# Low parts of the attention outputs computed by GpSimd in two operations in place of one VectorE operation

### What is the reference?

```python
def _L0_attn_ref(x, Wq, bq, Wk, bk, Wv, bv, Wo, bo):
    Q = proj(Wq, bq); K = proj(Wk, bk); V = proj(Wv, bv)      # 16 heads of 64
    logits = jnp.einsum('bhqd,bhkd->bhqk', Q, K) / scale
    attn = jnp.sin(OMEGA_0 * logits)
    out = jnp.einsum('bhqk,bhkd->bhqd', attn, V)
    out = out.transpose(0, 2, 1, 3).reshape(B, S, D_MODEL)
    return jnp.einsum('bsd,ed->bse', out, Wo) + bo

def _L0_ffn_ref(x, fast_b, w_fc, w_proj, u, v, gate):
    h = _bitlinear(x, w_fc) + gate * (x @ v.T @ fast_b.T @ u.T)
    r = jnp.maximum(h, 0.0)
    return _bitlinear(r * r, w_proj)

# x: (4, 4096, 1024)
x = x + _L0_attn_ref(_layernorm(x), ...)
x = x + _L0_ffn_ref(_layernorm(x), ...)
```

### Which lines change?

`o_lo` is taken from VectorE's program and put into GpSimd's. One scalar_tensor_tensor (high part times a constant, plus `TA`) becomes a tensor_scalar into a new buffer `TB`, a drain, and a tensor_tensor that adds `TA`. The semaphores are the same ones, and `lo` on VectorE is unchanged.

```diff
@@ -169,6 +169,7 @@
     TA = at("TA", 135168, [128, 512], F32)
+    TB = at("TB", 137216, [128, 512], F32)
     O = at("O", 143360, [128, 32768], F16)
@@ -1099,12 +1100,6 @@   # VectorE
-            def o_lo(u):
-                pc, qt = u // 4, u % 4
-                ve.wait_ge(s_ohi, u + 1)
-                ve.scalar_tensor_tensor(o_t(pc, 1, qt * 512, 512), o_t(pc, 0, qt * 512, 512), -CA, TA,
-                                        ALU.mult, ALU.add).then_inc(s_o, 1)
-
             def lo(g):
@@ -1115,12 +1110,8 @@
             for g in range(342):
                 lo(g)
-                for s in range(3 * g, 3 * g + 3):
-                    if s % 32 == 16 and s > 32:
-                        o_lo(s // 32 - 1)
                 if g == 176:
                     scales_pj()
-            o_lo(31)
@@ -1423,6 +1414,16 @@   # GpSimd
+            def o_lo(u):
+                pc, qt = u // 4, u % 4
+                gp.wait_ge(s_ohi, u + 1)
+                gp.tensor_scalar(TB, o_t(pc, 0, qt * 512, 512), -CA, None, ALU.mult)
+                gp.drain()
+                gp.tensor_tensor(o_t(pc, 1, qt * 512, 512), TB, TA, ALU.add).then_inc(s_o, 1)
+
+            for u in range(32):
+                o_lo(u)
+
             def lo2(tt):
```

### What does the profiler show before the change?

The page is one execution under the profiler, slowest core; times in us unless marked ns, Lnnn a source line. Parts: engine busy times, 40 slices in busy tenths (PEclk is TensorE's granted clock), DMA queues, the critical chain, the costliest instruction groups (busy, mean ns, idle before and its releaser), DMA issues.

```text
span 2936.1 us, 45971 instructions; the slowest of 8 cores (2921.3 to 2936.1 us)
## 1 busy us (share of the span) xinstructions
PE 2669.9 (91%) x16032; PEld 1290.3 (44%) x16032; DVE 2034.2 (69%) x1915; ACT 1652.5 (56%) x2000; POOL 159.0 (5%) x94
## 2 busy tenths in 40 slices
PE   3799999898888888888888888899999999999999
PEld 1344444343444444444444444444444444444444
DVE  5775768785999999999999999897812311311321
ACT  4643444444999999999999999543301300310310
POOL 0110111110000000000000000251000000000000
PEclk8778999999999999999999999999999999999999
DMA  7346777657231313120202010355511211211200
GB/s 255 112 149 204 224 223 215 209 177 204 60 94 37 94 37 94 37 80 9 66 8 69 9 37 26 126 189 180 166 65 58 72 72 44 72 72 44 72 29 29
DMA packets 185742, 295.11 MB, mean 101 GB/s; under 512 B 14240, under 2 KB 121760, under 8 KB 184880
## 3 DMA queue, kind: packets, MB, share of 16 engines
q1 hardware_dynamic: 185520, 292.16, 32.1%
HBM read 219.75 MB, written 72.36 MB: 99 GB/s over the span
## 4 chain that ended last, share of the span: by engine, by line
PE 46%; DVE 23%; issue 15%; ACT 7%; DMA 5%; DVEq 4%; SPq 1%; ACTq 0%; POOL 0%; POOLq 0%
DVE LO L1113 17%; PE psa L848 15%; PE psa L820 6%; PE psa L821 6%; ACT SIN L1342 5%; PE psa L689 4%; PE psa L691 4%; PE psa L682 2%; PE psa L684 2%; PE psa L713 2%; DMA TC<-wfcT 1%; DMA PW<-wprojT 1%; PE psa L723 1%; DVEq L959 1%; DVE TPJb L1020 1%
## 5 line engine op out<-in xcount | busy, mean ns | idle before, releaser
L1113 DVE SCALAR_TENSOR_TENSOR LO<-SIN 128x3072 f16<-128x3072 bf16 x342 | 1119.8, 3342 | 11.1 <-ACT SIN L1342 11.1
L1342 ACT ACTIVATE SIN<-psa,wk 128x1024 f32<-128x1024 f32 x1024 | 1050.2, 1137 | 27.3 <-PE psa L713 12.2
L713 PE MATMUL psa<-QS,KS 128*64 128x512 f16 x4096 | 554.3, 382 | 80.4 <-ACT SIN L1342 70.7
L848 PE MATMUL psa<-TPJb,R 128*128 128x512 bf16 x1920 | 419.8, 379 | 0.0
L713 PEld LDWEIGHTS psa<-QS,KS 128*64 128x64 f16 x4096 | 258.0, 109 | 312.0 <-issue 211.5
L820 PE MATMUL psa<-X2T,TFC 128*128 128x512 bf16 x1024 | 388.0, 379 | 0.4 <-DMA TFC<-tfc_d 0.4
L821 PE MATMUL psa<-X2T,TFC 128*128 128x512 bf16 x1024 | 387.9, 379 | 0.0
L723 PE MATMUL psa<-LO,VS 128*64 128x512 f16 x2048 | 286.4, 381 | 91.5 <-DVE LO L1113 90.8
L689 PE MATMUL psa<-XP,W 128*128 128x512 f16 x768 | 307.8, 401 | 15.2 <-DVE W L960 8.8
L691 PE MATMUL psa<-XP,W 128*128 128x512 f16 x768 | 307.4, 400 | 0.0
L723 PE MATMUL psa<-SIN,VS 128*64 128x512 bf16 x2048 | 299.8, 390 | 0.0
(11 more groups left out here) (128 smaller groups left out, 2332.9 us busy)
## 6 DMA issues: line engine op xcount, KB each, us to landing
TFC<-tfc_d SPq DMA_DIRECT2D x32, 1024.0 KB, 5.3
NAT<-wfc SPq DMA_DIRECT2D x32, 512.0 KB, 5.8
k_d<-HL SPq DMA_DIRECT2D x64, 256.0 KB, 4.0
v_d<-VHL SPq DMA_DIRECT2D x32, 512.0 KB, 5.2
TC<-wfcT SPq DMA_DIRECT2D x64, 256.0 KB, 4.1
KS<-k_d SPq DMA_DIRECT2D x64, 256.0 KB, 4.4
VS<-v_d SPq DMA_DIRECT2D x32, 512.0 KB, 6.0
NATP<-wproj SPq DMA_DIRECT2D x32, 512.0 KB, 5.2
```

The costliest lines, as they stand in the source:

```text
L713: last = pe.matmul(PS[2 * (s % 3) + hh][half * 64:(half + 1) * 64, :], lhsT=k_st(pc, kt, hh, half), rhs=QS[u % 2][:, hh * 512:(hh + 1) * 512],
L848: last = pe.matmul(PS[3 + n % 3], lhsT=r2(hl, f)[:, tt * 128:(tt + 1) * 128], rhs=TPJ[f][:, eh * 512:(eh + 1) * 512], start=(k == 0 and hl ...
L1113: ve.scalar_tensor_tensor(LO[g % 2][:, 0:n], sin_hi(g, 0, n), -CAV, SIN[g % 3][:, 0:n], ALU.mult, ALU.add).then_inc(s_lo, 1)
L1342: ac.activation(out=SIN[s // 3 % 3][:, (s % 3) * 1024:(s % 3 + 1) * 1024], in_=PSA[:, (s % 3) * 1024:(s % 3 + 1) * 1024], func=AF.Sin, sca ...
```

### How long did it take before?

| what | value |
| --- | --- |
| time, median of 3 (lowest to highest) | 2963.61 us (2957.4 to 3036.68) |
| profiled execution: time, span of its slowest core | 2937.62 us, 2936.1 us |
| busy share of the span: TensorE, VectorE, ScalarE, GpSimd | 91%, 69%, 56%, 5% |
| VectorE's share of the chain that ended last, and line 1113 alone | 23%, 17% |
| first and last `o_lo` on VectorE | 780.5 us, 1869.4 us |

### What did the forecast say?

VectorE was taken to set attention's pace, with ScalarE also full in the first half. Plus 21 us in the second half and 14 in the first made plus 35 on about 2960: 2996 us, range 2950 to 3025.

### Did it help?

The edit cost 1.9% of the run time.

The changed kernel took 1.0192 times the time of the kernel before (95% interval 1.0151 to 1.0233): 3013.47 and 3017.14 us against 2957.4 and 2963.61 us. That is some 55 us slower, and the interval lies on both sides of 2%. Executions in which the cores of one die had a lower granted clock and ran longer are left out of these times, and since on the chip of the first four experiments cores 4 to 7 had it in nearly every execution, of the kernel before too, the times given for those four are medians of cores 0 to 3, 2935.6 us for the kernel before.

What follows compares the result with a forecast made beforehand.

Steps and rivals of the forecast that it cites:

- not 35: Attention: the predicted total slowdown, 21 us in the second half plus 14 in the first, on about 2960 us.
- freeing it of 22 us of work is worth about 11 us: Attention: 32 VectorE operations of 0.68 us removed; alone worth about 11 us in the second half, next to nothing in the first.
- exclude each other: Behind attention, one engine waits for the other's whole operation: a one-column VectorE operation took 1.88 us beside GpSimd's add.
- slip in between two `lo` and hold up the second: Attention: each GpSimd operation runs between two `lo`, holding VectorE 2.0 us per unit against 0.68 removed.
- the next eviction doesn't wait: Attention: GpSimd has 35 us for each unit, so its operations finish before ScalarE's next eviction.
- the 21 us forecast for that half: Second half of attention: 1.3 us more for each of 16 units, 21 us.
- The rows that it built on: Profile rows behind attention: VectorE operations beside GpSimd adds took 1.88 us, and 2.42 instead of 0.43.
- The multiply was put at 0.8 us: GpSimd's one-operand multiply: between 0.43 us, VectorE's time for such a shape, and 1.2, the estimated add of 512 columns.
- The first half was put at plus 14 us: First half of attention: VectorE's idle 0.4 us per unit comes off, leaving 0.9 us times 16, 14 us.
- the forecast's own mechanism: Attention: GpSimd operations hold up `lo` by their own length, 2.0 us per unit.

Runs made afterwards that it cites:

- the first four experiments: Memsets replacing the changed kernel's GpSimd operations, 2919.0 us; the changed kernel with VectorE drains, 2984.8; with three `TA`, 2967.1; with more ScalarE work in the second half, 2957.8.

### Why the change cost 52 us in attention and not 35

**The main cause.** The kernel became 1.92% slower because GpSimd's multiply, which reads SBUF, got no turn beside VectorE's unbroken row of operations with two SBUF operands (`lo`, the low parts of the sine, 3.35 us each). In the second half of attention seven of the 16 multiplies, which need 1.49 us, took 37.8 to 39.8 us. ScalarE's next eviction, one for each unit of 512 outputs and some 35 us, needs the single buffer `TA` that the waiting unit has yet to give back, so ScalarE stopped seven times, up to 8.0 us each, and VectorE, which sets the pace, then waited 45.6 us for sines. Of attention's halves the second grew by 45.1 us and the first, in which ScalarE also sums the projection's weights, by 6.9.

**What the forecast had right.** It said that VectorE sets the pace, that freeing it of 22 us of work is worth about 11 us, and that GpSimd's operations and VectorE's two-operand operations exclude each other, so that the sum turns out slower. With GpSimd writing constants in place of reading, all 64 of its operations took 0.52 us and attention took 14 us less than before. The adds, GpSimd's second operation of each unit, also did as forecast where `lo` was ready: they ended within 3.9 us, behind the `lo` that was running, and held up the next one by 1.1 us. The Trainium skill, "SBUF — State Buffer", section "Who interferes with whom", states that a VectorE instruction with two SBUF inputs contends with a GpSimd instruction that reads SBUF and not with one that only writes, nor does one with a single input outside of certain modes. The runs agree on each: stretched up to 39.8 us with reads, 0.524 us for each memset, and 1.49 and 1.28 us beside a row of one-operand bn_stats put in the place of `lo`, which left VectorE no idle time. With the same row in two-operand pieces of that size multiplies waited up to 44.3 us.

**The step that failed.** The forecast let each GpSimd operation slip in between two `lo` and hold up the second, 2.0 us per unit, and from GpSimd's 35 us per unit it concluded that the next eviction doesn't wait. It thus took the exclusion for something fair. In the second half, where VectorE's next operation is always ready, the waiting multiply got no turn at the next boundary, nor at the ten behind it; it ran when ScalarE's own stop had left VectorE without work. So the eviction did wait, seven times and 47.4 us in all, and the 21 us forecast for that half were in fact 45. The rows that it built on had shown VectorE operations waiting for GpSimd behind attention, where VectorE has drains and gaps; that is not a row without gaps. Why the multiply was passed over and the add behind it was not, though both read SBUF, stays open.

**What shows that the lack of gaps is the cause.** In the first half ScalarE is as full as VectorE, the eviction delays the sines, and VectorE waits 0.3 to 0.6 us once per unit: there 15 of 16 multiplies were through in 4.1 us, and the last, 10.4 us, came when ScalarE's sums of the weights had ended. With one more sum on ScalarE in every 16 steps of the second half, some 40 us of added work, VectorE got such gaps there as well; the longest multiply was 4.1 us, and the second half became 30 us shorter, 560.6 us and not 590.9. Drains of VectorE, with gaps of 0.23 us, cut the longest multiply to 7.1 us and removed the long stops too, but their own price (15 us in the first half) ate what they won.

**What shows that `TA` turns waiting into loss.** With three buffers `TA` the multiply waited even longer, up to 109.6 us, yet ScalarE stopped three times and not seven, and attention was 20 us shorter than with one.

**Sizes.** The multiply was put at 0.8 us, between 0.43 and 1.2; undisturbed it takes 1.49, more than the add of two operands (1.26, put at 1.2). The first half was put at plus 14 us and gave 6.9: the multiply mostly fits the gap that VectorE has there anyway, and only one `lo` per unit is held, by 1.1 us (4.45 us against 3.35); less the 0.68 us removed that is 0.4 us for each of 16 units, or 7. What the forecast's own mechanism costs in the second half is seen best where GpSimd is served in time, with the added sums on ScalarE: 15 us over the kernel before, 6 of which are gaps that those sums make, where the forecast had 21. The other 30 us or more are the multiply's waiting.

### What carries over to other kernels?

Before work is moved to GpSimd beside a VectorE that never idles, count the SBUF operands of VectorE's row: with two, a GpSimd operation that reads SBUF may not run until that row breaks, however much spare time GpSimd has. One operand is no safe sign either: it was for bn_stats, but behind attention a one-operand tensor_scalar of VectorE that takes 0.43 us alone took 2.42 beside GpSimd's add. Then look for who waits for that operation: here one buffer passed the delay to an engine in the pacing loop, and more buffers cut the loss while the delay grew. A profile that shows an engine busy for two thirds of a window with operations that need 1.5 us may show waiting, not work; here the min of the group was its real length.

### What did the runs show of the hardware?

- Two-operand VectorE operations back to back kept a GpSimd multiply that reads SBUF waiting for up to 109.6 us where each took 3.35 us, and up to 44.3 us where each took 0.7. The exclusion has no fair order: some operations were still served without a visible gap, such as one multiply in the second half (1.82 us), five beside the pieces of 0.7 us (2.48 us each), and the adds right behind a multiply that had just been served, none of which took over 4.3 us in any run. What decides in those cases stays open.
- GpSimd's tensor_scalar of 128x512 from float16 to float32 took 1.49 us, longer than its tensor_tensor of that size (1.26), and a memset 0.52.
- TensorE's granted clock, 1.00 throughout the second half before, fell to 0.95 in a 100 us window with such pauses. In one of them TensorE stood idle for 7.2 us, until 1452.57; the granted clock was 0.50, the lower of its two levels (1.2 GHz), from 1449 to 1455.7 us and 1.00 from 1456 to 1523. VectorE sets the pace there, so no loss of its own could be told from it.
